# Spiking attention with half of the clips on ScalarE and half of the last spike passes on Pool

## The diff under test

In the first stage Pool makes the last pass (subtract, write bf16) of every second of the 24 steps. In the second stage ScalarE clips the upper half of the heads of each sequence: relu(4 - s), which is 4 - min(s, 4). Its value product uses values with their sign turned, and one more product of a constant -4 with those values, accumulated ahead of the four heads, restores 4 times the sum of the values. The copy of the values by ScalarE falls into two, one per sign.

```diff
             sem = {n: s1.sem(n) for n in ("in", "set", "tr", "half", "big", "xs", "mm", "read", "stats", "aggr", "var",
-                                          "rstd", "affine", "nhalf", "nbig", "spike")}
+                                          "rstd", "affine", "nhalf", "nbig", "spike", "pspike")}
             source = Combine(core, s1, r, add=core.x)
...
                     nc.gpsimd.tensor_tensor(rs[:, :], ve[:, :], core.neg_half[:, 0:3], ALU.pow).then_inc(sem["rstd"], 1)
+                    for n in range(1, 3 * NCH, 2):
+                        m, c = n // NCH, n % NCH
+                        pool.wait_ge(sem["nbig"], n + 1)
+                        nc.gpsimd.tensor_scalar(spikes[:, m, W * c:W * c + W], qkv[:, m, W * c:W * c + W], MAGIC, None,
+                                                ALU.subtract).then_inc(sem["pspike"], 1)
+                    pool.wait_ge(sem["pspike"], 3 * NCH // 2)
...
                         ts(one, one, 4.0, MAGIC, ALU.min, ALU.add).then_inc(sem["nbig"], 1)
-                        dve.wait_ge(sem["nbig"], n + 1)
-                        ts(spikes[:, m, W * c:W * c + W], one, MAGIC, None, ALU.subtract).then_inc(sem["spike"], 1)
-                    dve.wait_ge(sem["spike"], 3 * NCH)
+                        if n % 2 == 0:
+                            dve.wait_ge(sem["nbig"], n + 1)
+                            ts(spikes[:, m, W * c:W * c + W], one, MAGIC, None, ALU.subtract).then_inc(sem["spike"], 1)
+                    dve.wait_ge(sem["spike"], 3 * NCH // 2)
...
             att = s2.sb("att", [P, 2, UNIT, P], BF16)
+            four, minus_four = s2.sb("four", [P, 1]), s2.sb("minus_four", [P, P], BF16)
             ohalf, obig = s2.sb("ohalf", [P, 2, P]), s2.sb("obig", [P, 2, P])
             o, ot = s2.sb("o", [P, 2, G, P]), s2.sb("ot", [P, 2, W])
             ps_v = s2.ps("ps_v", [P, 1, 1024], BF16)
             ps_s, ps_o, ps_m = s2.ps("ps_s", [P, 2, 512]), s2.ps("ps_o", [P, 2, 512]), s2.ps("ps_m", [P, 2, 512])
-            sem = {n: s2.sem(n) for n in ("in", "set", "v_tr", "v", "clear_even", "clear_odd", "score", "att", "pv", "ohalf",
+            sem = {n: s2.sem(n) for n in ("in", "set", "v_tr", "v", "clear_even", "clear_odd", "score", "att_low", "att_high", "pv", "ohalf",
                                           "obig", "o", "o_tr", "ot", "mm", "hb", "out", "normed")}
...
                         if n >= 2:
-                            pe.wait_ge(sem["att"], n - 1)
+                            pe.wait_ge(sem["att_high" if half else "att_low"], n // 2)
                         nc.tensor.matmul(ps_s[:, half, :], spikes[:, 1, P * b:P * b + P],
                                          spread[:, c % 2, UNIT * half:UNIT * half + UNIT, P * g:P * g + P],
                                          start=True, stop=True).then_inc(sem["score"], 1)
                     def value_product(n):
                         b, half = n // 2, n % 2
-                        pe.wait_ge(sem["att"], n + 1)
+                        pe.wait_ge(sem["att_high" if half else "att_low"], n // 2 + 1)
                         pe.wait_ge(sem["v"], b // G + 1)
                         if half == 0 and b >= 2:
                             pe.wait_ge(sem["ohalf"], b - 1)
+                        if half:
+                            nc.tensor.matmul(ps_o[:, b % 2, P // 2:P], minus_four[:, :], v[:, b // G % 2, b % G, P // 2:P],
+                                             start=True, stop=False)
                         for j in range(UNIT):
                             hd = slice(HD * (UNIT * half + j), HD * (UNIT * half + j + 1))
                             last = nc.tensor.matmul(ps_o[:, b % 2, hd], att[:, n % 2, j, :], v[:, b // G % 2, b % G, hd],
-                                                    start=True, stop=True)
+                                                    start=half == 0, stop=half == 0 or j == UNIT - 1)
                         last.then_inc(sem["pv"], 1)
...
                 def _(act):
+                    act.wait_ge(sem["set"], 1)
                     for n in range(NU + 3):
                         c, k = n // (2 * G), n % (2 * G)
+                        if n < NU and n % 2:
+                            act.wait_ge(sem["score"], n + 1)
+                            if n >= 2:
+                                act.wait_ge(sem["pv"], n - 1)
+                            nc.scalar.activation(att[:, 1, :, :], bank4(ps_s[:, 1, :]), ACT.Relu, bias=four[:, 0:1],
+                                                 scale=-1.0).then_inc(sem["att_high"], 1)
                         m = n - 3
...
                                 act.wait_ge(sem["pv"], 2 * G * (nxt - 1))
-                            nc.scalar.copy(flat(v[:, nxt % 2, :, :]), ps_v[:, 0, 0:W]).then_inc(sem["v"], 1)
+                            got = ps_v[:, 0, 0:W].rearrange("p (g n) -> p g n", n=P)
+                            nc.scalar.copy(v[:, nxt % 2, :, 0:P // 2], got[:, :, 0:P // 2])
+                            nc.scalar.mul(v[:, nxt % 2, :, P // 2:P], got[:, :, P // 2:P], -1.0).then_inc(sem["v"], 1)
                         if k == 5 and c >= 1:
...
                     ts = nc.vector.tensor_scalar
+                    nc.vector.memset(four[:, :], 4.0)
+                    nc.vector.memset(minus_four[:, :], -4.0)
                     nc.vector.tensor_copy(ident_bf[:, :], core.ident[:, :]).then_inc(sem["set"], 1)
...
-                        ts(att[:, n % 2, :, :], bank4(ps_s[:, n % 2, :]), 4.0, None, ALU.min).then_inc(sem["att"], 1)
+                        ts(att[:, 0, :, :], bank4(ps_s[:, 0, :]), 4.0, None, ALU.min).then_inc(sem["att_low"], 1)
...
                         c, k = n // (2 * G), n % (2 * G)
-                        if n < NU:
+                        if n < NU and n % 2 == 0:
                             clip(n)
```

## The computation

```python
THRE = 4.0

def spike(x):
    return jnp.floor(jnp.clip(x, 0.0, THRE) + 0.5)

B, N, C = x.shape
H = 8
hd = C // H
scale = hd ** (-0.5)
xs = spike(x)
qkv = jnp.einsum('bnc,dc->bnd', xs, Wqkv)
mu = qkv.mean(axis=(0, 1))
var = qkv.var(axis=(0, 1))
qkv = (qkv - mu) * jax.lax.rsqrt(var + EPS) * gamma + beta
qkv = qkv.reshape(B, N, 3, H, hd).transpose(2, 0, 3, 1, 4)
q = spike(qkv[0])
k = spike(qkv[1])
v = spike(qkv[2])
attn = jnp.einsum('bhnd,bhmd->bhnm', q, k)
attn = spike(attn)
out = jnp.einsum('bhnm,bhmd->bhnd', attn, v) * scale
out = out.transpose(0, 2, 1, 3).reshape(B, N, C)
out = spike(out)
return jnp.einsum('bnc,dc->bnd', out, Wproj) + bproj
```

## The kernel as it stood

| What | Value |
|---|---|
| median of three runs | 3379.4 us (3369.47 to 3380.34) |
| the profiled execution, its own time | 3378.78 us |
| its span in the profile | 3376.6 us |
| granted TensorE clock, mean over the span | 0.866 of full speed |
| busy TensorE (matmul), VectorE, ScalarE, Pool | 2491.3, 1846.2, 1219.5, 1520.3 us |
| busy weight loads of TensorE | 1933.5 us |

### One profiled run, no edit

How to read it: one execution, slowest core, us unless ns; L and a number is a source line. 1 busy time by engine, 2 the same in 40 slices (tenths; PEclk the granted TensorE clock), 3 DMA queues, 4 the chain that set the end, 5 groups by cost and what they waited for, 6 DMA issues and landing times. The chain is left out here.

```text
span 3376.6 us, 48465 instructions
## 1 busy us (share of the span) xinstructions
PE 2491.3 (74%) x14025; PEld 1933.5 (57%) x14025; DVE 1846.2 (55%) x5474; ACT 1219.5 (36%) x2765; POOL 1520.3 (45%) x1434
## 2 busy tenths in 40 slices
PE   0089899999969949964669873995245598689993
PEld 0056665756647749961447672674234466469992
DVE  8868889787635631128835614677456466301114
ACT  0134334242456625533236541442011112335551
POOL 4356666675431345542111343343757146505552
PEclk9999999999989969986779886887566777899996
DMA  9699900000000137740000061000144211127775
GB/s 142 129 108 121 94 1 10 0 1 10 1 14 16 33 97 212 213 140 14 13 18 17 22 197 58 13 13 5 50 132 131 66 41 45 52 70 226 222 228 157
DMA packets 301222, 264.53 MB, mean 78 GB/s; under 512 B 49737, under 2 KB 263664, under 8 KB 300785
## 3 DMA queue, kind: packets, MB, share of 16 engines
q1 hardware_dynamic: 273456, 220.30, 30.5%
q0 software_dynamic: 23360, 39.95, 3.7%
q10 hardware_dynamic: 4224, 2.10, 0.2%
HBM read 170.55 MB, written 90.33 MB: 77 GB/s over the span
## 5 line engine op out<-in xcount | busy, mean ns | idle before, releaser
L1292 PE MATMUL l0a_ps_a<-s_zb,l0a_w 128*128 128x512 f32 x512 | 244.3, 603 | 13.6 <-DVE l0a_mid L1161 13.3
L986 POOL TENSOR_TENSOR l0a_spec<-l0a_prods 128x1024 f32<-128x1024 f32 x64 | 166.6, 2604 | 150.0 <-DVE l0a_prods L910 149.9
L2600 POOL DMA_INDIRECT returned<-l3f_ex_yout,l3f_ex_back x158 | 155.2, 982 | 65.7 <-issue 65.3
L1304 PEld LDWEIGHTS l0a_ps_o<-l0a_w,l0a_mid 128*128 128x128 f32 x1024 | 132.1, 191 | 66.0 <-issue 49.5
L2514 ACT ACTIVATE l3f_ex_mid<-l3f_ex_ps_u,l3f_ex_weights 128x256 f32<-128x256 f32 x316 | 124.0, 475 | 108.2 <-PE l3f_ex_ps_u L2471 108.1
L910 DVE TENSOR_TENSOR l0a_prods<-l0a_ps_a,s_kf 128x1024 f32<-128x1024 f32 x128 | 150.6, 1218 | 18.8 <-PE l0a_ps_a L820 9.5
L2531 DVE TENSOR_SCALAR l3f_ex_back<-l3f_ex_xin 128x2 int32<-128x2 f32 x79 | 13.4, 170 | 269.4 <-PE l3f_ex_ps_o L2481 269.4
L2367 POOL DMA_INDIRECT slots_in<-l_staged,l_to x128 | 126.8, 990 | 69.5 <-issue 68.9
L2481 PEld LDWEIGHTS l3f_ex_ps_o<-l3f_ex_weights,l3f_ex_mid 128*128 128x128 f32 x1264 | 153.4, 192 | 4.2
L2481 PE MATMUL l3f_ex_ps_o<-l3f_ex_weights,l3f_ex_mid 128*128 128x128 f32 x1264 | 153.8, 275 | 0.0
L2471 PE MATMUL l3f_ex_ps_u<-l3f_ex_xt,l3f_ex_weights 128*128 128x256 f32 x632 | 151.1, 382 | 0.0
(11 more groups left out here) (670 smaller groups left out, 6938.2 us busy)
## 6 DMA issues: line engine op xcount, KB each, us to landing
l3f_ex_weights<-in_L_ffn_packed_dram SPq DMA_DIRECT2D x79, 514.0 KB
l0f_ex_weights<-in_L_ffn_packed_dram SPq DMA_DIRECT2D x64, 514.0 KB
slots_in<-zero SPq DMA_DIRECT2D x1, 24897.0 KB, 217.4
l1f_ex_weights<-in_L_ffn_packed_dram SPq DMA_DIRECT2D x23, 514.0 KB
l3f_ex_xin<-slots_in SPq DMA_DIRECT2D x79, 129.0 KB
slots_in<-zero SPq DMA_DIRECT2D x1, 8256.0 KB, 84.7
l0f_ex_xin<-slots_in SPq DMA_DIRECT2D x64, 129.0 KB
returned<-zero SPq DMA_DIRECT2D x1, 8192.0 KB, 106.9
```

What stands on the lines that cost most here:

```text
L986: nc.gpsimd.tensor_tensor(self.spec[:, k, :, :, :].rearrange("p m g n -> p m (g n)"), pairs[:, :, 0, :], pairs[:, :, 1, :], ALU.add).then_ ...
L1292: last = nc.tensor.matmul(self.ps_u[:, t, part, :], self.w1[:, col:col + P], self.xt[:, i % 2, :], start=True, stop=True)
L1304: last = nc.tensor.matmul(self.ps_o[:, i % 2, P * g:P * g + P], self.mid[:, i % 2, m, P * g:P * g + P], self.w2[:, m, :], start=(m == 0), ...
L2600: nc.gpsimd.indirect_dma_start(core.returned[0:last_row + 1, :], bass.IndirectOffsetOnAxis(back[:, k, t:t + 1], 0), yout[:, k, t, :], None ...
```

## Expected

ScalarE's 17.0 us was to limit the spike stretch; in the loop no engine was full, and waits between clip, scores and value product stayed. Gains of 1.5 and 14.5, some 16 us of 3379.4, gave 3363 us, range 3350 to 3375.

## On the chip

The kernel needs nearly the same time, 0.19% less.

The changed kernel takes 3367.56 us, median of 20 runs (3360.06 to 3372.84); the kernel before took 3374.38 us in 20 runs (3364.84 to 3380.34). The ratio is 0.9981, with a 95% interval of 0.9975 to 0.9987: of 3374.38 us that is 6.4 us less (4.4 to 8.4). The three runs that the prediction started from had a median of 3379.4, so 5 us of the step from there to the new time are only a better known start.

What follows compares the result with a forecast made beforehand.

Steps and rivals of the forecast that it cites:

- the loop: Attention loop, 78.8 us for 32 sequences: splitting the clips saves 14.5 us, range 11 to 19.
- the spike stretch: Spiking attention's first stretch, 20.1 us: 12 VectorE passes go to Pool, ScalarE's 17.0 us becomes the limit, 1 to 2 us shorter.
- the forecast's likeliest outcome: Whole kernel: faster by over 0.3%, given chance 0.68; within 0.3% was given 0.27.
- the bound on Pool's pass: Spike stretch: Pool's pass bounded by a 1261 ns two-input addition, within the 1.4 us ScalarE takes for two passes.
- The forecast's rival: Spike stretch: VectorE holds Pool's passes to twice 1261 ns, ending 12 us later; without loop gain about 3391 us; slower, chance 0.05.
- The moved terms: Attention loop: 21 us of VectorE's 42.4 us clip moves to ScalarE as 22 us more, at 694 ns a relu.
- VectorE's other work: Attention loop: VectorE's some 70 us falls only by the 21 us of moved clips, to some 49.
- 1.95 us for each of the 32 sequences: Attention loop: expected time per sequence with both clip halves side by side, from 2.46; 16 us less over 32.

## Review

### Why the prediction was right on the loop, wrong on the spike stretch, and too high in the gain

The outcome, outright: the change gains 6.4 us (ratio 0.9981, 0.9975 to 0.9987) because half of the clips left VectorE for ScalarE. TensorE's scores then waited 12.3 us for clips where they had waited 21.4, and the attention loop fell by 9.6 us, from 78.2 to 68.6. The change gains no more because the spike passes given to Pool cost 3.9 us ahead of the loop, and because five output passes in the loop are now held beside Pool's additions, which by an estimate from chunks at the same clock costs some 3.5 us. Pool's part alone, without the split of the clips, made the kernel slower, 1.0016 of before (1.0003 to 1.0030); the split of the clips alone, with all spike passes back on VectorE, gave 0.9961 (0.9946 to 0.9975).

- **Forecast and result.** A gain of 16 us was forecast, 0.49%, with 3363 us as the time; 6.4 us came. The range of 3350 to 3375 holds the 3367.6 us, but the forecast's likeliest outcome, faster by over 0.3%, did not come: 0.19% is within 0.3%. That 3363 lies so near is in part luck: the three runs that it started from were 5 us high, and the same gain from 3374.4 us would have given 3358.

- **The spike stretch was said to get shorter by 1 to 2 us; it got longer by 3.9.** The step that failed is the bound on Pool's pass. It was taken from a Pool addition of the same 128x512 with two inputs, 1261 ns, as if one input could only be faster. The pass takes 1480 ns with VectorE quiet, which is already over the 1.42 us that ScalarE needs for two of its relus, so Pool could not keep up even alone. Beside VectorE it takes 1785 ns, and VectorE's passes go from 420 and 427 to 583 and 696. By an estimate from these rows, twelve passes at 1.46 us would have ended about where VectorE ended before (2.2 us until the first may start, and 17.5, against 20.1 us). So Pool's own pace takes the forecast gain away, and the 0.3 us by which each pass gets longer beside VectorE makes the loss. With the passes back on VectorE the way from the first relu to the first scores was 31.1 us again, as before the change, against 35.0.

- **The forecast's rival had half of the mechanism, at the wrong size.** The way to a slower kernel was said to be Pool's pass held by VectorE beside it, at twice the addition's 1261 ns, ending 12 us late. The pass took 1785 ns, 1.4 times the addition's time, of which 1480 are its own and 305 the hold, and the passes ended 3.9 us late. That Pool holds VectorE's passes too was not in the forecast. The Trainium skill (SBUF — State Buffer, "Who interferes with whom") says that VectorE in a two-port mode and GpSimd share one pair of ports, and that the one that starts first has it for the whole instruction while the other stops. The holds in both directions agree with a shared port. Their extent doesn't: whole instructions in turn would make 2.73 us for a pair of steps (three VectorE passes, 1.27, and Pool's 1.46), and 1.82 were measured.

- **The loop was said to gain 14.5 us, 11 to 19; it gained 9.6.** The moved terms were right: ScalarE's clip takes 691 ns against 694 in the forecast, the clips on VectorE fell from 42.4 to 22.0 us, and no engine was full (TensorE busy for 51.1 of 68.6 us, VectorE 56.0, ScalarE 37.3). The step that failed is that VectorE's other work was carried over unchanged. With the clips of every second unit gone, the pass that ends the output spikes now meets Pool's addition of the bias, which used to lie beside clips from PSUM and lengthened only the pass behind them, by 0.1 us. Five such passes take 1.25 to 1.28 us in place of 0.23, which is 5.2 us of VectorE, and the next clips and the turn of the outputs wait behind them. With the additions made ahead of the loop all passes took 0.23 us and the loop 63.8 us, a gain of 14.4. That this meets the forecast's number is in part luck: its 1.95 us for each of the 32 sequences was worked out from no row, and the loop's time moves with the clock.

- **With both undone**, all spike passes on VectorE and the additions ahead of the loop, the kernel took 3359.7 us, 0.9955 of before (0.9938 to 0.9972), or 15.2 us less, and 15.5 less in the trace: the two losses are what lay between the result and a gain near the forecast's 16.

- **What stays open** is what the clock does to the loop, and why. Three executions of the same loop, with the additions in it, took 68.6, 69.5 and 71.3 us with a mean granted TensorE clock of 0.77, 0.75 and 0.69, so between its levels of 1.2 and 2.4 GHz; the two without them took 63.8 and 62.7 at 0.81 and 0.86. At the same granted clock of 1.00 a chunk of four sequences took 8.36 us with a held pass and 7.67 without, so the five holds make some 3.5 of the 4.8 us between 68.6 and 63.8, and the rest goes with the clock. Whether the clock rose because the waits were fewer was not separated. Four buffers for the clipped scores in place of two, the other suspect, moved the waits of the clips from value products to scores and shortened the loop by 2.4 us at most, at a clock of 0.79.

### What to carry to other kernels

A pass moved to an idle engine has to be costed by a row of that engine with the same operation, or by its rate against the slowest partner of the pipeline; a row of another operation is no bound, even when it reads more. Before giving Pool work beside VectorE, or changing when VectorE's passes from SBUF to SBUF run, look at which Pool instructions lie beside them: a change that only removes work from VectorE can move its passes into a Pool instruction that holds them. When a change has two parts, run each alone: here one gained and the other lost.

### What the runs showed of the hardware

- A Pool subtraction of a constant, 128x512 from f32 to bf16, took 1480 ns alone (1.46 us from start to start), 2.9 ns for each of the 512 elements in a row, more than Pool's two-input f32 addition of the same size at 1261 ns and 3.5 times VectorE's 427 ns. Whether the subtraction or the bf16 output makes it slow was not measured. The Trainium skill (GPSIMD Engine Reference, "Engine selection") calls one-input operations there roughly line-rate; this measurement differs, and it decides.
- A Pool addition of 1.27 us held a VectorE pass of 0.23 us from SBUF to SBUF until the addition had ended, five times in each of four kernels' loops, and did not hold VectorE's clips from PSUM, which took 0.68 to 0.69 us beside it. This agrees with what the Trainium skill (SBUF — State Buffer, "Who interferes with whom") says of the shared ports, by the 1.25 to 1.28 us of the held passes.
- The hold is not always for the whole instruction: beside Pool's 1785 ns subtraction VectorE got three passes through in each 1.82 us, at 583 and 696 ns in place of 423 and 427.
